# Linear attention: the value and output weights of each head multiplied on the chip, and all heads of a batch summed in one PSUM bank

## The chip, the cores and the metric

The kernel runs on one NeuronCore of a Trainium2 chip. The metric is the device time of one execution in microseconds (us). The core has five engines with queues of their own that run in order and meet through semaphores: TensorE (PE, with its weight loads shown apart as PEld), VectorE (DVE), ScalarE (ACT), GpSimd (POOL) and SyncE (SP). PSUM has eight banks of 512 float32 columns; matmuls write there, and ACT or DVE copy from there to SBUF. In the code `mm(out, a, b)` computes `a` transposed times `b`: `a` is loaded as weights, `b` streams through.

## The reference, cut to what matters

The whole program is a stack of eight sublayers over 4 batches of 512 rows of 128 numbers. Only the first, linear attention with 8 heads, is touched:

```python
def _L0_attn_a_ref(x, Wq, Wk, Wv, Wg, bg, Wo, qk_gain):   # x is layer-normed
    q = (x @ Wq.T).reshape(Bs, Tp, H, DK).transpose(0, 2, 1, 3)
    k = (x @ Wk.T).reshape(Bs, Tp, H, DK).transpose(0, 2, 1, 3)
    v = (x @ Wv.T).reshape(Bs, Tp, H, DV).transpose(0, 2, 1, 3)
    g = jax.nn.sigmoid(x @ Wg.T + bg).transpose(0, 2, 1)
    q, k = _rms_norm(q) * qk_gain, _rms_norm(k)
    ...
    attn = softmax(masked q k^T / sqrt(DK)) inside chunks of 64 rows
    y_in = attn @ v
    state = state * gamma + k^T v         # from chunk to chunk
    y = y_in + q @ state
    ...
    return y.reshape(heads side by side) @ Wo.T   # added to x
```

Since a head's output is a mixing matrix (rows by rows) times its values, and its part of the result is that times its slice of Wo, the product may be bracketed either way.

## The kernel before, in words

The program has eight stages with a barrier of semaphores between them. The stage of the change is `linear_attention`, the first 355 us; each engine has a function of that name that writes its instructions out in a fixed order. There are 32 units of work (4 batches z times 8 heads h, called head n = 8z + h), and a loop over steps t from -4 to 32 in which several heads are in flight: step t does the scores of head t, the mixing of head t-1, the turning (transposing) of q and k of head t+1, and the projections of head t+2.

On PE, step t issues in this order (lines of the profile): `scores(t)` L395 (8 instructions; a float32 matmul of 128 columns is two), `turned_scores(t)` L402 (6), `mix(t-1)` L422 (8), `turn_q(t+1)` L380 (4 transposes), `project_qk(t+2)` L364 (16), `turn_k(t+1)` L387 (4), `turn_probs(t)` L410 (4), `out_rows(t-1)` L432 (8), `project_v(t+2)` L372 (8). Once per batch there follow `turn_x` L328, `gates` L336 and `decays` L348 to L354, in three successive steps.

On ACT, step t issues `exps(t)` L947, `keep_raw(t)`, `keep_y(t-1)`, `keep_q(t+1)`, `squares(t+2)` L976, `keep_k(t+1)`, `keep_probs(t)`, once per batch `log_gates` L932 and L933, then `keep_values(t+2)`, and once per batch `keep_x`. All the "keep" functions are copies from PSUM to SBUF and have the line of the helper, L918.

The value v of a head is projected into PSUM bank 2, and the same bank serves the transposes of q and of k. So `project_v(t+2)` begins with

```python
need(pe, s.a_kT, n)          # n = t+2: keep_k(t+1) has emptied bank 2
```

`mix` computes a head's output transposed (128 value dimensions by 512 rows) in bank 6: the values a_v are the weights, and the mixing matrix a_mt streams in four pieces of 512, 384, 256 and 128 columns. `keep_y` copies it to a_yT, and `out_rows` multiplies by the head's slice of Wo and adds into bank 7 over the eight heads of a batch. After the eighth, `add_rows` on DVE (L1406) adds bank 7 to the residual. Bank 6 also takes, between two heads, the transposed x, the gates and the decays of the next batch, so these and `mix` wait for each other.

The weights arrive by two DMAs at the start; PE waits for the first of them (with a_qkv, a_wo and a_wg) at step -3.

Of the kernel before, what the change touches and what calls it, by code (L numbers as in the profile page):

```python
# [21 lines left out]
P = 128  # L22
# [89 lines left out]
def program(nc, x_in, w_in, c_in, r_in, out, scratch, c_at):  # L112
# [3 lines left out]
    with ExitStack() as ctx:  # L116
# [35 lines left out]
        def carve(n):  # L152
            at = taken[0]
            taken[0] += n
            assert taken[0] <= 24576, taken
            return arena[:, at:at + n]
# [8 lines left out]
        a_yT = carve(2 * 512).rearrange("p (z t) -> p z t", z=2)  # L165
# [85 lines left out]
            a_kt a_kT a_s a_st a_max a_exp a_raw a_sum a_p a_pt a_pT a_cross a_y a_yT a_wo a_add a_v a_vin  # L251
# [52 lines left out]
        def need(eng, sem, n):  # L304

            if n > 0:
                eng.wait_ge(sem, n)
# [5 lines left out]
        def _(pe):  # L313
# [7 lines left out]
            def linear_attention():  # L321

                def turn_x(t):
                    z = (t + 4) // HA
                    pe.wait_ge(gs.ln, z + 1)
                    need(pe, s.a_yT, heads_by(t - 1))
                    for j in range(NT):
                        last = tr(ps[:, 6, j * P:(j + 1) * P], Y[:, NT * z + j, :], ident)  # L328
                    last.then_inc(s.a_xT_ps, 1)

                def gates(t):
                    z = (t + 3) // HA
                    pe.wait_ge(s.a_xT, z + 1)
                    need(pe, s.a_yT, heads_by(t - 1))
                    for j in range(NT):
                        last = mm(ps[:, 6, j * HA:(j + 1) * HA], a_xT[:, z % 2, j * P:(j + 1) * P], W("a_wg"),  # L336
                                  start=True, stop=True)
                    last.then_inc(s.a_gate_ps, 1)

                def decays(t):  # L340
                    z = (t + 2) // HA
                    pe.wait_ge(s.a_decay, z + 1)
                    need(pe, s.a_yT, heads_by(t - 1))
                    log = lambda j, n: a_gate[:, z % 2, j * HA:(j + 1) * HA].unsqueeze(1).broadcast_to([P, n, HA])
                    for i in range(NT - 1):
                        n, at = 2 * (NT - 1 - i), cross_at(i)
                        to = ps[:, 6, HA * at:HA * (at + n)].rearrange("p (n h) -> p n h", h=HA)
                        mm(to, C("cross"), log(i, n), start=i == 0, stop=True, skip_group_check=True)  # L348
                        for j in range(i + 1, NT):
                            k = 2 * (j - i) - 1  # L350
                            last = mm(to[:, k:k + 1], C("half0"), log(j, 1), start=False, stop=True,
                                      skip_group_check=True)
                            if j < NT - 1:
                                mm(to[:, k + 1:n], C("ones"), log(j, n - k - 1), start=False, stop=True,  # L354
                                   skip_group_check=True)
                    last.then_inc(s.a_gsum, 1)
# [11 lines left out]
                def project_v(n):  # L368
                    z, h = n // HA, n % HA
                    need(pe, s.a_kT, n)  # L370
                    for j in range(NT):
                        last = mm(ps[:, 2, j * P:(j + 1) * P], a_xT[:, z % 2, j * P:(j + 1) * P],  # L372
                                  W("a_qkv", 2048 + h * P, 2048 + (h + 1) * P), start=True, stop=True)
                    last.then_inc(s.a_v, 1)
# [38 lines left out]
                def mix(n):  # L413
                    pe.wait_ge(s.a_pT, n + 1)
                    pe.wait_ge(s.a_cross, n + 1)
                    pe.wait_ge(s.a_vin, n + 1)
                    need(pe, s.a_yT, n)
                    pe.wait_ge(s.a_xT, begun(n, -4))
                    pe.wait_ge(s.a_gate_in, begun(n, -3))
                    pe.wait_ge(s.a_gamma, begun(n, -2))  # L420
                    for i in range(NT):
                        last = mm(ps[:, 6, i * P:], a_v[:, n % 4, i, :], a_mt[:, n % 2, i, 0:(NT - i) * P],  # L422
                                  start=i == 0, stop=i == NT - 1, skip_group_check=True)
                    last.then_inc(s.a_y, 1)

                def out_rows(n):
                    z, h = n // HA, n % HA
                    pe.wait_ge(s.a_yT, n + 1)
                    if h == 0:
                        need(pe, s.a_add, z)  # L430
                    for j in range(NT):
                        last = mm(ps[:, 7, j * P:(j + 1) * P], a_yT[:, n % 2, j * P:(j + 1) * P],  # L432
                                  W("a_wo", 128 * h, 128 * h + 128), start=h == 0 and j == 0, stop=h == HA - 1,
                                  skip_group_check=True)
                    last.then_inc(s.a_wo, 1)

                for t in range(-4, HEADS + 1):
# [15 lines left out]
                    if head(t - 1):  # L453
                        out_rows(t - 1)
# [460 lines left out]
        def _(act):  # L915
# [4 lines left out]
            def linear_attention():  # L920

                def keep_x(t):
                    z = (t + 4) // HA
                    act.wait_ge(s.a_xT_ps, z + 1)
                    need(act, s.a_v, HA * (z - 1))
                    copy(a_xT[:, z % 2, :], ps[:, 6, :]).then_inc(s.a_xT, 1)
# [8 lines left out]
                def decays(t):  # L935
                    z = (t + 1) // HA
                    act.wait_ge(s.a_gsum, z + 1)
                    need(act, s.a_cross, HA * (z - 1))
                    act.activation(a_dec[:, z % 2], ps[:, 6, 0:96].rearrange("p (n h) -> p n h", h=HA), ACT.Exp,
                                   scale=-1.0).then_inc(s.a_gamma, 1)  # L940
# [17 lines left out]
                def keep_y(n):  # L958
                    act.wait_ge(s.a_y, n + 1)
                    need(act, s.a_wo, n - 1)  # L960
                    copy(a_yT[:, n % 2, :], ps[:, 6, :]).then_inc(s.a_yT, 1)
# [28 lines left out]
                for t in range(-4, HEADS + 1):  # L990
# [5 lines left out]
                    if head(t - 1):  # L996
                        keep_y(t - 1)
# [6 lines left out]
                    if head(t):  # L1004
                        keep_probs(t)
                    if begins(t, -2):
                        log_gates(t)
# [283 lines left out]
        def _(dve):  # L1291
# [55 lines left out]
            def linear_attention():  # L1347
                stream = lambda z: X[:, NT * z:NT * z + NT, :]

                def add_gate_bias(t):  # L1350
# [4 lines left out]
                    after(tt(g.rearrange("p (j h) -> p j h", j=NT), ps[:, 6, 0:32].rearrange("p (j h) -> p j h", j=NT),  # L1355
# [48 lines left out]
                def add_rows(z):  # L1404
                    dve.wait_ge(s.a_wo, HA * (z + 1))
                    tt(stream(z), stream(z), ps[:, 7, :].rearrange("p (j d) -> p j d", j=NT), ALU.add)\  # L1406
                        .then_inc(s.a_add, 1)
# [777 lines left out]
def heads_by(n):  # L2185

    return min(max(n + 1, 0), HEADS)


# [3 lines left out]


def begun(t, lag):

    return min(max((t - lag) // HA + 1, 0), NB)
# [127 lines left out]
```

## Time and profile before

| what | us |
|---|---|
| median of 3 runs | 2269.24 (2257.24 to 2271.30) |
| the profiled execution, its time | 2261.32 |
| its span from first to last instruction | 2259.5 |
| PE busy in the span | 1630.8 (72%) |
| DVE / ACT / POOL busy | 1318.2 / 1083.2 / 874.8 |

A row of the timeline gives the start, the duration, engine, line, operation and how many instructions of a kind were merged; in brackets stands how long the engine was idle before and who released it. A row of windows gives, for a stretch, the busy time of each engine, the TensorE clock that was granted (1.00 is its higher level, 2.4 GHz, 0.50 its lower, 1.2 GHz), and DMA activity. Matmul ends are modelled; the starts of successive weight loads (PEld) show the pace of PE best.

### The profile page before, as it was taken

What the parts mean: (1) busy time and instruction counts of PE and PEld (TensorE: products, weight loads), DVE (VectorE), ACT (ScalarE), POOL (GpSimd) and SP (SyncE); (2) the same over time, 40 slices, a digit from 0 to 9 for tenths busy, and PEclk for the clock granted to TensorE, in tenths of its full rate; (3) what the DMA queues carried; (4) which work ended last, traced back from release to release, by engine and by line L of the source; (5) the groups of instructions that cost most, each with busy time, mean ns of one, the idle gap of its engine ahead of it and who ended that gap; (6) DMA issues with size and microseconds to landing.
All of it is one profiled execution on the core that took longest, in us unless ns stands there. A gap on an engine that the chain in (4) does not pass through costs nothing. (4 is left out here: it accounts for less than half of the span.)

```text
span 2259.5 us, 37774 instructions
## 1 busy us (share of the span) xinstructions
PE 1630.8 (72%) x13344; PEld 1160.5 (51%) x13344; DVE 1318.2 (58%) x3740; ACT 1083.2 (48%) x2727; POOL 874.8 (39%) x628
## 2 busy tenths in 40 slices
PE   6999996889988568988868998884011166455586
PEld 5888883666666333445436666662010055344464
DVE  3454545886776245567568777752968745433344
ACT  3565664877787245654347778762000022222132
POOL 1232234766665013244366666640544402100102
PEclk9999998999999868998779999997555578777578
DMA  4000000111111000000001111100000001000001
GB/s 178 1 1 1 1 1 12 30 27 24 28 30 22 6 0 1 1 1 2 1 20 27 27 26 29 24 20 5 0 0 0 0 1 38 0 0 0 0 4 53
DMA packets 31073, 36.43 MB, mean 16 GB/s; under 512 B 19120, under 2 KB 21168, under 8 KB 30512
## 3 DMA queue, kind: packets, MB, share of 16 engines
q1 hardware_dynamic: 29872, 32.01, 5.4%
q8 instruction: 106, 1.74, 0.3%
q0 software_dynamic: 1024, 2.10, 0.3%
q14 instruction: 71, 0.58, 0.1%
HBM read 12.08 MB, written 3.15 MB: 7 GB/s over the span
## 5 line engine op out<-in xcount | busy, mean ns | idle before, releaser
L918 ACT ACTIVATE arena<-ps 128x512 f32<-128x512 f32 (+5 forms) x684 | 373.8, 606 | 297.9 <-PE ps L318 143.1
L318 PE MATMUL ps<-consts,arena 128*128 128x128 f32 x416 | 89.1, 362 | 296.4 <-DVEq L1695 139.8
L318 PEld LDWEIGHTS ps<-consts,arena 128*128 128x128 f32 x416 | 61.1, 181 | 328.1 <-DVEq L1695 141.6
L1053 ACT ACTIVATE arena<-arena,g_small 128x128 f32<-128x128 f32 x512 | 199.0, 404 | 0.5
L1153 ACT ACTIVATE arena<-ps 128x320 f32<-128x320 f32 (+4 forms) x256 | 132.5, 561 | 137.4 <-PE ps L676 134.6
L1460 DVE CUSTOM_DVE_ANT_0 arena<-ps,consts,g_ss 128x128 f32<-128x128 f32 x512 | 145.6, 347 | 77.1 <-PE ps L482 72.2
L1962 POOL TENSOR_TENSOR arena<-arena,consts 128x512 f32<-128x512 f32 (+1 forms) x64 | 92.9, 1452 | 194.3 <-ACT arena L1153 194.2
L1983 POOL TENSOR_TENSOR arena<-arena 128x512 f32<-128x512 f32 x64 | 82.1, 1282 | 183.8 <-DVE arena L1468 183.7
L2036 POOL TENSOR_TENSOR arena<-arena 128x2048 f32<-128x2048 f32 x16 | 109.5, 6842 | 99.9 <-DVE arena L1687 99.9
L676 PE MATMUL ps<-arena 32*128 32x160 f32 (+4 forms) x1024 | 119.9, 454 | 21.1 <-ACT arena L1153 10.5
L1879 POOL TENSOR_TENSOR rstd<-rstd,consts 128x4 f32<-128x4 f32 (+2 forms) x16 | 28.8, 1798 | 262.4 <-DVE rstd L1317 219.9
L1467 DVE TENSOR_TENSOR arena<-ps,tabs 128x512 f32<-128x512 f32 x128 | 87.7, 685 | 50.7 <-ACT arena L1022 44.8
L1993 POOL TENSOR_TENSOR g_ss<-g_ss,consts 128x8 f32<-128x8 f32 x64 | 105.4, 1647 | 7.1
L1805 DVE SCALAR_TENSOR_TENSOR arena<-ps,arena 128x128 f32<-128x128 f32 x256 | 72.1, 344 | 61.8 <-PE ps L850 60.3
L1402 DVE TENSOR_REDUCE arena<-arena 128x8 f32<-128x1032 f32 x32 | 39.3, 1228 | 115.7 <-ACT arena L976 115.7
L583 PE MATMUL ps<-arena,weights 128*128 128x512 f32 (+1 forms) x192 | 101.4, 639 | 6.0 <-ACT arena L1082 4.1
L676 PEld LDWEIGHTS ps<-arena 32*128 32x128 f32 x1024 | 60.8, 204 | 87.4 <-ACT arena L1153 53.9
L1996 POOL TENSOR_TENSOR g_ss<-g_ss,consts 128x8 f32<-128x8 f32 x64 | 104.7, 1636 | 0.0
L1053 ACT ACTIVATION_READ_ACCUMULATOR arena<-arena,g_small 128x1 f32 x512 | 103.8, 203 | 0.0
L1909 POOL TENSOR_TENSOR arena<-arena,consts 128x8 f32<-128x8 f32 x32 | 52.6, 1645 | 124.2 <-DVE arena L1402 124.2
L2052 POOL DMA_INDIRECT sorted_rows<-arena,e_idx x32 | 30.9, 967 | 169.6 <-DVE arena L1805 162.3
L1986 POOL TENSOR_TENSOR arena<-arena 128x512 f32<-128x512 f32 x64 | 81.4, 1271 | 38.8 <-issue 35.2
(249 smaller groups left out, 4287.2 us busy)
## 6 DMA issues: line engine op xcount, KB each, us to landing
arena<-arena SPq DMA_DIRECT2D x112, 128.0 KB, 2.3
weights<-in_w SPq DMA_DIRECT2D x1, 5069.0 KB, 24.0
weights<-in_w SPq DMA_DIRECT2D x1, 2052.0 KB, 12.5
arena<-Y SPq DMA_DIRECT2D x16, 128.0 KB
arena<-Y SPq DMA_DIRECT2D x16, 127.0 KB
consts<-in_c SPq DMA_DIRECT2D x1, 1278.0 KB, 8.6
out<-X SPq DMA_DIRECT2D x1, 1024.0 KB, 5.1
sorted_rows<-arena,e_idx POOLq DMA_INDIRECT x32
```

The source lines that it names most:

```text
L318: last = tr(ps[:, bank, j * P:(j + 1) * P], src(j), ident)
L583: mm(ps[0:m, 4 + c % 2, :], W("f_w1", at, at + m), g_hnT, start=True, stop=True)\
L676: last = mm(ps[:, 2 * (st % 2) + hh, 0:n], b_kT[rows, k % 2, r, j * P:(j + 1) * P], b_qT[rows, k % 2, j * P:j * P + n], start=True, stop=True)
L918: copy = lambda o, i: act.activation(o, i, ACT.Copy)
L1053: last = act.activation(g_p[:, n % 2, 4 * hf + i, :], g_sc[:, 4 * hf + i, :], ACT.Exp, scale=-1.0, bias=g_mn[:, h:h + 1], accum_out=g_rs[: ...
L1153: act.activation(b_p[:, U % 2, 2 * gp:2 * gp + 2, at:at + n], ps[:, b:b + 2, 0:n], ACT.Exp, scale=float(HD) ** -0.5).then_inc(s.b_exp, 1)
L1460: last = dve.tensor_tensor_reduce(g_sc[:, 4 * hf + i, :], ps[:, 4 + hf, i * P:(i + 1) * P], C("mask_f" if n % NT else "mask_f0"), g_ss[:, ...
L1467: tt(heads(low[0]), heads(src), table(tabs_at), ALU.mult)
L1962: pool.tensor_tensor(v, v, m.unsqueeze(1).broadcast_to([P, NG, n]), ALU.mult)\
L1993: stepped_after(pool.tensor_tensor(ss[:, 8:16], ss[:, 8:16], C("neghalf", 0, 8), ALU.pow))
L1996: pool.tensor_tensor(ss[:, 0:8], ss[:, 0:8], C("neghalf", 0, 8), ALU.pow).then_inc(gs.root, 1)
L2036: pool.tensor_tensor(c_mix[:, u % 2].rearrange("p (h d t) -> p h d t", h=HB, t=HB), c_e[:, u % 2].unsqueeze(2).broadcast_to(full), vals.un ...
```

## The change

Once, before the first head's values are projected, PE and ACT compute for each head the product a_vo of the transposed value weights and the output weights (`fold_weights`, twice, four heads each, at steps -3 and -2: four transposes into bank 3, a copy on ACT, four matmuls into bank 4, a copy on ACT). `project_v` uses a_vo in place of the value weights. `mix` then makes rows (512 rows by 128 outputs) directly and adds them over the eight heads in bank 6: ten matmuls of 128 by 128 by 128 per head, with the mixing matrix as weights. `keep_y` on ACT and `out_rows` on PE are gone; `add_rows` waits for `mix` and reads bank 6. The transposed x, the gates and the decays move to bank 7.

```diff
+                def fold_weights(half):
+                    for k in range(4):
+                        h = 4 * half + k
+                        last = tr(ps[:, 3, k * P:(k + 1) * P], W("a_qkv", 2048 + h * P, 2048 + (h + 1) * P), ident)
+                    last.then_inc(s.a_wT_ps, 1)
+                    pe.wait_ge(s.a_wT, half + 1)
+                    need(pe, s.a_vo, half)
+                    for k in range(4):
+                        h = 4 * half + k
+                        last = mm(ps[:, 4, k * P:(k + 1) * P], a_wT[:, k, :], W("a_wo", h * P, (h + 1) * P),
+                                  start=True, stop=True)
+                    last.then_inc(s.a_vo_ps, 1)
...
                 def project_v(n):
                     z, h = n // HA, n % HA
                     need(pe, s.a_kT, n)
+                    pe.wait_ge(s.a_vo, h // 4 + 1)
                     for j in range(NT):
                         last = mm(ps[:, 2, j * P:(j + 1) * P], a_xT[:, z % 2, j * P:(j + 1) * P],
-                                  W("a_qkv", 2048 + h * P, 2048 + (h + 1) * P), start=True, stop=True)
+                                  a_vo[:, h, :], start=True, stop=True)
...
                 def mix(n):
+                    z, h = n // HA, n % HA
                     pe.wait_ge(s.a_pT, n + 1)
                     pe.wait_ge(s.a_cross, n + 1)
                     pe.wait_ge(s.a_vin, n + 1)
-                    need(pe, s.a_yT, n)
-                    pe.wait_ge(s.a_xT, begun(n, -4))
-                    pe.wait_ge(s.a_gate_in, begun(n, -3))
-                    pe.wait_ge(s.a_gamma, begun(n, -2))
-                    for i in range(NT):
-                        last = mm(ps[:, 6, i * P:], a_v[:, n % 4, i, :], a_mt[:, n % 2, i, 0:(NT - i) * P],
-                                  start=i == 0, stop=i == NT - 1, skip_group_check=True)
-                    last.then_inc(s.a_y, 1)
-
-                def out_rows(n):
-                    z, h = n // HA, n % HA
-                    pe.wait_ge(s.a_yT, n + 1)
                     if h == 0:
                         need(pe, s.a_add, z)
-                    for j in range(NT):
-                        last = mm(ps[:, 7, j * P:(j + 1) * P], a_yT[:, n % 2, j * P:(j + 1) * P],
-                                  W("a_wo", 128 * h, 128 * h + 128), start=h == 0 and j == 0, stop=h == HA - 1,
-                                  skip_group_check=True)
-                    last.then_inc(s.a_wo, 1)
+                    for i in range(NT):
+                        for j in range(i, NT):
+                            last = mm(ps[:, 6, j * P:(j + 1) * P], a_mt[:, n % 2, i, (j - i) * P:(j - i + 1) * P],
+                                      a_v[:, n % 4, i, :], start=h == i == j == 0, stop=h == HA - 1,
+                                      skip_group_check=True)
+                    last.then_inc(s.a_y, 1)
...
-                    if head(t - 1):
-                        out_rows(t - 1)
+                    if -3 <= t < -1:
+                        fold_weights(t + 3)
                     if head(t + 2):
                         project_v(t + 2)
...
-                def keep_y(n):
-                    act.wait_ge(s.a_y, n + 1)
-                    need(act, s.a_wo, n - 1)
-                    copy(a_yT[:, n % 2, :], ps[:, 6, :]).then_inc(s.a_yT, 1)
+                def fold_weights(half):
+                    act.wait_ge(s.a_wT_ps, half + 1)
+                    need(act, s.a_vo_ps, half)
+                    copy(a_wT, ps[:, 3, :].rearrange("p (h d) -> p h d", h=4)).then_inc(s.a_wT, 1)
+                    act.wait_ge(s.a_vo_ps, half + 1)
+                    copy(a_vo[:, 4 * half:4 * half + 4, :], ps[:, 4, :].rearrange("p (h d) -> p h d", h=4))\
+                        .then_inc(s.a_vo, 1)
...
                     if head(t):
                         keep_probs(t)
+                    if -3 <= t < -1:
+                        fold_weights(t + 3)
                     if begins(t, -2):
                         log_gates(t)
...
                 def add_rows(z):
-                    dve.wait_ge(s.a_wo, HA * (z + 1))
-                    tt(stream(z), stream(z), ps[:, 7, :].rearrange("p (j d) -> p j d", j=NT), ALU.add)\
+                    dve.wait_ge(s.a_y, HA * (z + 1))
+                    tt(stream(z), stream(z), ps[:, 6, :].rearrange("p (j d) -> p j d", j=NT), ALU.add)\
                         .then_inc(s.a_add, 1)
```

`turn_x`, `gates` and `decays` (and the ACT and DVE functions that read them) use bank 7 where they used bank 6, and lose their waits for a_yT; `turn_x` waits for a_gamma of the batch before in its place.

## Rows read from the trace of the kernel before

**Rows 1.** Windows: stretch, its length, busy us of PE, PEld, DVE, ACT, POOL, clock, DMA.
```profile
14.20:46.10 31.90, 26.56 (x156) 24.29 (x157) 9.69 (x30) 13.24 (x27) 6.14 (x5) 0.89 0.41 176
46.10:339.70 293.60, 290.64 (x2032) 255.02 (x2031) 145.28 (x497) 178.20 (x462) 86.07 (x90) 0.98 0.00 1
339.70:356.70 17.00, 12.15 (x73) 9.36 (x71) 3.04 (x15) 5.99 (x16) 3.51 (x8) 1.00 0.00 1
```

**Rows 2.** Timeline of PE's weight loads, one step in the steady part.
```profile
330.83 1.87 PEld L364 LDWEIGHTS ps<-weights,arena 128*128 128x128 f32 x16
332.62 0.47 PEld L387 LDWEIGHTS ps<-consts,arena 128*128 128x128 f32 x4
...
333.49 0.97 PEld L432 LDWEIGHTS ps<-weights,arena 128*128 128x128 f32 x8
334.49 0.97 PEld L372 LDWEIGHTS ps<-weights,arena 128*128 128x128 f32 x8
335.38 0.97 PEld L395 LDWEIGHTS ps<-arena 128*128 128x128 f32 x8
...
337.57 0.30 PEld L422 LDWEIGHTS ps<-arena 128*128 128x128 f32 x2
...
339.73 0.47 PEld L380 LDWEIGHTS ps<-consts,arena 128*128 128x128 f32 x4
```

**Rows 3.** Timeline of ACT in the same step.
```profile
332.93 1.02 ACT L976 ACTIVATE arena<-ps 128x1024 f32<-128x1024 f32 x1 [1.14 <-PE ps L364]
333.85 1.08 ACT L918 ACTIVATE arena<-ps 128x512 f32<-128x512 f32 x2
```

**Rows 4.** Timeline and a window of step 0, which has no out_rows.
```profile
39.35 1.86 PEld L364 LDWEIGHTS ps<-weights,arena 128*128 128x128 f32 x16 [0.24 <-issue]
...
43.00 0.97 PEld L372 LDWEIGHTS ps<-weights,arena 128*128 128x128 f32 x8 [0.78 <-ACT arena L918]
...
42.00:44.00 2.00, 1.46 (x13) 1.22 (x13) 1.23 (x1) 1.44 (x3) 0.14 (x1) 1.00 0.00 0
```

**Rows 5.** Timeline of the start, from the arrival of the weights.
```profile
16.71 1.78 PEld L336 LDWEIGHTS ps<-weights,arena 128*128 128x128 f32 x8 [1.75 <-DMA weights<-in_w]
...
18.37 3.53 PEld L364 LDWEIGHTS ps<-weights,arena 128*128 128x128 f32 x16
...
21.78 1.20 PEld L372 LDWEIGHTS ps<-weights,arena 128*128 128x128 f32 x8
...
22.24 1.02 ACT L976 ACTIVATE arena<-ps 128x1024 f32<-128x1024 f32 x1 [6.24 <-PE ps L364]
23.16 0.22 ACT L932 ACTIVATE arena<-arena 128x32 f32<-128x32 f32 x1
...
24.97 0.30 PEld L348 LDWEIGHTS ps<-arena,consts 128*128 128x128 f32 x2 [1.99 <-ACT arena L933]
```

**Rows 6.** Timeline and windows of two batch borders: decays to the next turn_q.
```profile
185.73 0.30 PEld L348 LDWEIGHTS ps<-arena,consts 128*128 128x128 f32 x2 [1.18 <-ACT arena L933]
...
194.44 0.47 PEld L380 LDWEIGHTS ps<-consts,arena 128*128 128x128 f32 x4
...
267.36 0.30 PEld L348 LDWEIGHTS ps<-arena,consts 128*128 128x128 f32 x2 [1.18 <-ACT arena L933]
...
274.38 0.47 PEld L380 LDWEIGHTS ps<-consts,arena 128*128 128x128 f32 x4
...
189.30:194.40 5.10, 5.10 (x16) 3.25 (x15) 3.37 (x14) 2.03 (x9) 0.90 (x2) 0.67 0.00 0
270.90:274.40 3.50, 3.50 (x17) 2.39 (x16) 3.16 (x14) 2.03 (x9) 0.00 (x0) 1.00 0.00 0
```

**Rows 7.** Timeline of the end of the stage: the last mix, keep_y, add_rows.
```profile
349.99 0.30 PEld L422 LDWEIGHTS ps<-arena 128*128 128x128 f32 x2
...
352.45 0.60 ACT L918 ACTIVATE arena<-ps 128x512 f32<-128x512 f32 x1 [2.51 <-PE ps L422]
...
354.29 0.69 DVE L1406 TENSOR_TENSOR X<-X,ps 128x512 f32<-128x512 f32 x1 [7.13 <-PE ps L432]
```

More of the change, by code:

```diff
@@ L164, in program @@
         a_mt = carve(2 * NT * 640).rearrange("p (z i t) -> p z i t", z=2, i=NT)
-        a_yT = carve(2 * 512).rearrange("p (z t) -> p z t", z=2)
+        a_wT = carve(512).rearrange("p (h d) -> p h d", h=4)
+        a_vo = carve(1024).rearrange("p (h d) -> p h d", h=HA)
         a_xT = carve(2 * 512).rearrange("p (z t) -> p z t", z=2)
@@ L250, in program @@
             a_zero a_xT_ps a_xT a_gate_ps a_gate_in a_decay a_gsum a_gamma a_qk a_sq a_ss a_rn a_qn a_kn a_qt a_qT
-            a_kt a_kT a_s a_st a_max a_exp a_raw a_sum a_p a_pt a_pT a_cross a_y a_yT a_wo a_add a_v a_vin
+            a_kt a_kT a_s a_st a_max a_exp a_raw a_sum a_p a_pt a_pT a_cross a_y a_add a_v a_vin a_wT_ps a_wT a_vo_ps a_vo
             b_zero b_xT_ps b_hT b_lat_ps b_lat_in b_kvq b_ss b_rn b_qn b_rt b_rope b_kr b_tps b_qT_in b_kT_in
@@ L325, in turn_x @@
                     pe.wait_ge(gs.ln, z + 1)
-                    need(pe, s.a_yT, heads_by(t - 1))
+                    need(pe, s.a_gamma, z)
                     for j in range(NT):
-                        last = tr(ps[:, 6, j * P:(j + 1) * P], Y[:, NT * z + j, :], ident)
+                        last = tr(ps[:, 7, j * P:(j + 1) * P], Y[:, NT * z + j, :], ident)
                     last.then_inc(s.a_xT_ps, 1)
@@ L333, in gates @@
                     pe.wait_ge(s.a_xT, z + 1)
-                    need(pe, s.a_yT, heads_by(t - 1))
                     for j in range(NT):
-                        last = mm(ps[:, 6, j * HA:(j + 1) * HA], a_xT[:, z % 2, j * P:(j + 1) * P], W("a_wg"),
+                        last = mm(ps[:, 7, j * HA:(j + 1) * HA], a_xT[:, z % 2, j * P:(j + 1) * P], W("a_wg"),
                                   start=True, stop=True)
@@ L342, in decays @@
                     pe.wait_ge(s.a_decay, z + 1)
-                    need(pe, s.a_yT, heads_by(t - 1))
                     log = lambda j, n: a_gate[:, z % 2, j * HA:(j + 1) * HA].unsqueeze(1).broadcast_to([P, n, HA])
@@ L346, in decays @@
                         n, at = 2 * (NT - 1 - i), cross_at(i)
-                        to = ps[:, 6, HA * at:HA * (at + n)].rearrange("p (n h) -> p n h", h=HA)
+                        to = ps[:, 7, HA * at:HA * (at + n)].rearrange("p (n h) -> p n h", h=HA)
                         mm(to, C("cross"), log(i, n), start=i == 0, stop=True, skip_group_check=True)
@@ L925, in keep_x @@
                     need(act, s.a_v, HA * (z - 1))
-                    copy(a_xT[:, z % 2, :], ps[:, 6, :]).then_inc(s.a_xT, 1)
+                    copy(a_xT[:, z % 2, :], ps[:, 7, :]).then_inc(s.a_xT, 1)
                 def log_gates(t):
@@ L938, in decays @@
                     need(act, s.a_cross, HA * (z - 1))
-                    act.activation(a_dec[:, z % 2], ps[:, 6, 0:96].rearrange("p (n h) -> p n h", h=HA), ACT.Exp,
+                    act.activation(a_dec[:, z % 2], ps[:, 7, 0:96].rearrange("p (n h) -> p n h", h=HA), ACT.Exp,
                                    scale=-1.0).then_inc(s.a_gamma, 1)
@@ L995, in linear_attention @@
                         keep_raw(t)
-                    if head(t - 1):
-                        keep_y(t - 1)
                     if head(t + 1):
@@ L1354, in add_gate_bias @@
                     need(dve, s.a_gsum, z - 1)
-                    after(tt(g.rearrange("p (j h) -> p j h", j=NT), ps[:, 6, 0:32].rearrange("p (j h) -> p j h", j=NT),
+                    after(tt(g.rearrange("p (j h) -> p j h", j=NT), ps[:, 7, 0:32].rearrange("p (j h) -> p j h", j=NT),
                              wide(R("bg"), [P, NT, HA], 1), ALU.add))
@@ L2182, in head @@
     return 0 <= n < HEADS
-def heads_by(n):
-    return min(max(n + 1, 0), HEADS)
 def begins(t, lag):
     return (t - lag) % HA == 0 and 0 <= (t - lag) // HA < NB
-def begun(t, lag):
-    return min(max((t - lag) // HA + 1, 0), NB)
 def cross_at(i):
```

## The prediction

> **What bounds the kernel now.** I read the windows first, to see how much of the time the change can reach. The stage ends near 355 us of a span of 2259.5 us, so everything behind it only slides. From the first mix to the last full step PE is busy 290.6 of 293.6 us at a clock of 0.98, ACT 178.2 us, DVE 145.3 us [rows 1]. That reads as PE-bound, and a change that takes matmuls away looks like a gain. The timeline of one step shows whether this holds at the place where they are taken away.
>
> In a step PE's weight loads follow each other at a fixed pace: project_qk takes 332.62 - 330.83 = 1.79 us for 16 instructions, 0.112 each; turn_k and turn_probs take 0.87 us together; out_rows starts at 333.49 and its 8 loads at 0.111 would end at 334.38, but project_v starts at 334.49 [rows 2]. These 0.11 us are the one place in the step where PE is late. project_v writes bank 2, which keep_k empties. ACT starts the squares of head t+2 at 332.93, as soon as project_qk is done (it had been idle 1.14 us for that), takes 0.92 us to its next start, and then makes two copies from 333.85 in 1.08 us: keep_k, until about 333.85 + 0.54 = 334.39, and keep_probs, until 334.93 [rows 3]. So project_v starts 0.1 us after keep_k ends, and out_rows stands in a gap that PE would have to wait out anyway.
>
> A second place shows this without out_rows. Step 0 has none, since no head is mixed yet. There project_qk starts at 39.35 and project_v at 43.00, 3.65 us later, with 0.78 us of idle that ACT's copy ended [rows 4]. In the steady step it is 334.49 - 330.83 = 3.66 us [rows 2]. With or without the 0.89 us of out_rows the interval is the same.
>
> The circle that sets the step is therefore: project_qk on PE, squares and keep_k on ACT, project_v, scores, turned scores, mix and turn_q on PE, project_qk again.
>
> **The change part by part.**
>
> *out_rows removed (8 instructions per head, 32 heads).* PE loses 8 x 0.111 = 0.89 us per head, 28 us in all. In the steps up to 29 project_v still starts when keep_k has ended, so this becomes 0.89 + 0.11 = 1.00 us of waiting in front of project_v. Worth: 0. Behind project_v nothing moves: scores need keep_probs (about 334.93) and start at 335.38 as before.
>
> *keep_y removed (one copy of 0.60 us per head, 19 us of ACT).* It stands before keep_q, and after both ACT waits for project_qk, 1.14 us idle in front of the squares [rows 3]. That idle grows to about 1.7 us. Worth: 0. If ACT did not wait there, it would be worth up to 0.54 us a step, but the row says it does.
>
> *mix, 20 instructions for 8.* Both stream 2560 columns (2 x 1280). Before, 337.57 to 339.73 = 2.16 us. After, 20 instructions of 128 columns with a load each, the very form of project_qk: 20 x 0.1115 = 2.23 us. mix lies in the circle, so +0.07 per head, for 31 heads +2.2 us. The trace has no row of this mix, so the ends: 20 times the bare column pace, nothing; and 20 x 0.121 (eight loads of L372 in 0.97 us with the whole last load counted) = 2.43, +0.27 per head, +8.4 us. I take +0.07, as L364 and L395 run the same shape from the same memory.
>
> *Waits of mix, turn_x, gates, decays on bank 6 gone; a wait of mix for add_rows at each new batch.* add_rows sits on DVE behind the sums of its step and before the next maxima, as before, and its last matmul comes earlier now (mix instead of out_rows). mix of the new batch comes after scores and turned scores of the next step, some 2 us later. Worth: 0. If add_rows were late, all of PE would stand behind mix; its 0.69 us [rows 7] would be the price, three times.
>
> *fold_weights, first half (step -3).* It comes before the gates and after the weights' DMA, so it delays everything. PE's pace there is (21.78 - 18.37)/16 = 0.21 us per instruction [rows 5]. Four transposes 0.85, ACT's copy 0.60 with about 0.3 us for the two hand-overs, eight matmuls 1.70: from 16.71 to 20.15. The gates then take 18.37 - 16.71 = 1.66, to 21.8. project_qk of head 0 follows. In the trace the pace doubles during L372, at about 22 us (8 loads in 1.20 us), so I give project_qk its full pace: 1.79, to 23.6.
>
> *fold_weights, second half (step -2).* On ACT it stands between the squares of head 0 and the logarithm of the gates, which gate PE's decays. Squares at 23.6 + 0.31 = 23.9 (0.31 as from 332.62 to 332.93), next start 0.92 later at 24.8, copy 0.60, to 25.4; eight matmuls 0.89 and about 0.3 for hand-overs, to 26.6; second copy 0.60, to 27.2; then from the first exponential to the decays 24.97 - 23.16 = 1.81 us [rows 5], of which a table load is most: decays at 29.0 instead of 24.97. Cost: +4.0 us. Upper end: the lower pace until the end of this half, project_qk to 25.2, matmuls 1.70: decays at 31.7, +6.8. Lower end: the clock is granted all through; the window of the start has 0.89 over 31.9 us, so 3.5 us are the most to be had back [rows 1], +0.5.
>
> *The end.* The last mix starts at 349.99; its result was copied at 352.45, multiplied, and added at 354.29 [rows 7]. Now add_rows starts where keep_y did: 354.29 - 352.45 = 1.84 us saved: -1.8.
>
> *The clock at the batch borders.* After decays of the batch that starts at 185.73 the clock was 0.67 over the next 5.1 us, and the way to the next turn_q took 8.71 us; at 267.36 it stayed 1.00, and the same work took 7.02 [rows 6]. A dip costs 1.7 us; the trace has two in three borders. With 1 us more idle per step there may be three, or longer ones; I put 0, with -3.4 and +5.1 as ends.
>
> Sum: +4.0 + 2.2 - 1.8 = +4.4 us. Against the profiled execution's own 2261.3 us that is 2265.7; it lay below the median of the three runs, 2269.2. The four times known (2269.2, 2271.3, 2257.2, 2261.3) have a mean of 2264.8, and I forecast 2264.8 + 4.4 = 2269. That is no change: one per cent, 22.6 us, is about what a measurement here can tell from none.
>
> **The rivals.**
>
> *Faster: PE's saving comes through.* If project_v could start earlier than keep_k's end allows, 29 steps would each gain 0.89 + 0.11 - 0.07, at least 0.82 us: -24 us, with start and end -24 + 4.0 - 1.8 = -22, about 2243. For it: PE's busy share of 99%. Against it: the 0.11 us, and the interval of 3.65 us in a step without out_rows.
>
> *Slower: the clock falls in the pauses.* PE would now stand still for 1.0 us in each step, and the only dips in the steady part follow a pause of 1.18 us and the decays [rows 6]. At a dip a step, 1.7 us each, 28 of them make +47 us, 2316. It decides from about ten more dips on, where the sum passes one per cent. Against it: in step 0 PE paused 0.78 us before project_v and the window around it shows 1.00; in the last 17 us, with PE busy 12.2, the clock also read 1.00 [rows 1, 4]. The Trainium skill (TensorE: Matmul & The Clock Gate, section "A second HAM failure mode: psum-queue depth-cycling") speaks for it: a kernel whose PE idles briefly but often between groups of matmuls had its clock go up and down, and lost throughput by it. By that rule the time would be the 2316 of this rival; the trace agrees at the borders and not at the short pauses.
>
> *Slower by the start.* All upper ends together, 6.8 + 8.4 + 5.1 - 1.8 = +18.5, stay under one per cent.
>
> **How the numbers follow.** The forecast has 0.85, the gain 0.06, the clock 0.09. The forecast's ends are 0.5 + 0 - 1.8 - 3.4 = -5 and +18.5; with the spread of the runs about their mean (-8, +7), and both lower or both upper ends together unlikely, I take 2251 to 2288; the two rivals lie outside with their 0.15. Faster by over 1%: 0.07; within: 0.83; slower: 0.10 (the clock, and a little from the upper end).
>
> **What would show it.** Right: project_v's idle, released by ACT's copy, near 1.0 us in almost every step; 3.66 us from project_qk to project_v as before; the step at 9.41 us for 9.34 (339.73 - 330.39, of which PE is idle 1.0); ACT's idle before the squares at 1.7; decays near 29 us; add_rows right behind the last mix; the stage over at about 359 us. The prediction is wrong if the step falls below 9 us, if the clock between 46 and 340 us falls below 0.95, or if the new mix takes more than 2.4 us.

## The result, and the profile after

The changed kernel takes 2274.41 us (median of 20 runs, 2267.72 to 2285.91), the kernel before, run beside it on the same chip, 2265.97 (20 runs, 2255.56 to 2282.24). The ratio, taken over all runs, is 1.0042 with a 95% interval of 1.0026 to 1.0058: slower by about 9.5 us, between 5.9 and 13.1. The forecast was 4.4 us more, called no change by one per cent. The time lies in its range, but the loss is clear of the noise and twice what its sum said.

The first reading is where in the program the time went. Between the stages SyncE waits for DVE at a barrier, so its longest single waits are the lengths of stages. The wait for the stage of the change, first in the kernel before:

```profile
SPq L2110 <- DVEq L1823: 349.9, 1, 349.9
```

and in the kernel after:

```profile
SPq L2116 <- DVEq L1829: 357.3, 1, 357.3
```

The stage is 7.4 us longer. The next of these waits is 343.9 us in both, two others 29.7 to 29.9 in both. Unchanged code is not always so even: four waits of a late stage add up to 214.5 us before and 226.4 after, but to between 204 and 228 in the profiles of this study, whatever was changed; so nothing is read from them.

The windows of after, cut at the first mix and at the end of the last full step, answer to [rows 1] (columns as there):

```profile
14.20:51.50 37.30, 31.40 (x180) 28.22 (x181) 9.93 (x31) 15.51 (x31) 6.15 (x5) 0.95 0.37 157
51.50:339.60 288.10, 264.76 (x2090) 247.35 (x2089) 140.95 (x482) 158.91 (x419) 83.31 (x87) 0.98 0.01 1
```

PE was busy 290.6 of 293.6 us in the steady part before; now 264.8 of 288.1. PE's idle time in it has gone from 3.0 to 23.3 us, and the granted clock is 0.98 as it was. PE does less and the step is no shorter. The steady step of after, PE's weight loads, answers to [rows 2], and the ACT rows under it to [rows 3]:

```profile
330.63 1.86 PEld L376 LDWEIGHTS ps<-weights,arena 128*128 128x128 f32 x16
332.42 0.47 PEld L400 LDWEIGHTS ps<-consts,arena 128*128 128x128 f32 x4
332.86 0.47 PEld L423 LDWEIGHTS ps<-consts,arena 128*128 128x128 f32 x4
334.29 0.97 PEld L385 LDWEIGHTS ps<-arena 128*128 128x128 f32 x8 [0.96 <-ACT arena L921]
...
337.37 2.31 PEld L435 LDWEIGHTS ps<-arena 128*128 128x128 f32 x20
339.60 0.47 PEld L393 LDWEIGHTS ps<-consts,arena 128*128 128x128 f32 x4
...
332.73 1.02 ACT L982 ACTIVATE arena<-ps 128x1024 f32<-128x1024 f32 x1 [1.19 <-PE ps L376]
333.65 1.08 ACT L921 ACTIVATE arena<-ps 128x512 f32<-128x512 f32 x2
```

Here project_qk is L376, turn_k L400, turn_probs L423, project_v L385, mix L435, turn_q L393. Where out_rows stood there are 0.96 us of idle, ended by ACT's copy (keep_k). From project_qk to project_v it is 334.29 - 330.63 = 3.66 us, to the hundredth as before. The mix takes 339.60 - 337.37 = 2.23 us for its 20 instructions. The step is 9.41 us long.

The start of after, from the arrival of the weights, PE's loads, answers to [rows 5] (L327 and L333 are the transposes and products of fold_weights, L349 the gates, L360 the decays):

```profile
16.99 0.71 PEld L327 LDWEIGHTS ps<-consts,weights 128*128 128x128 f32 x4 [1.71 <-DMA weights<-in_w]
18.79 1.78 PEld L333 LDWEIGHTS ps<-weights,arena 128*128 128x128 f32 x8 [1.09 <-ACT arena L921]
20.45 1.83 PEld L349 LDWEIGHTS ps<-weights,arena 128*128 128x128 f32 x8
22.16 3.53 PEld L376 LDWEIGHTS ps<-weights,arena 128*128 128x128 f32 x16
25.57 0.87 PEld L327 LDWEIGHTS ps<-consts,weights 128*128 128x128 f32 x4
27.59 1.78 PEld L333 LDWEIGHTS ps<-weights,arena 128*128 128x128 f32 x8 [1.15 <-ACT arena L921]
...
32.01 0.30 PEld L360 LDWEIGHTS ps<-arena,consts 128*128 128x128 f32 x2 [0.93 <-ACT arena L936]
...
51.49 2.31 PEld L435 LDWEIGHTS ps<-arena 128*128 128x128 f32 x20
```

The first mix of the kernel before:

```profile
46.08 0.30 PEld L422 LDWEIGHTS ps<-arena 128*128 128x128 f32 x2
```

From the first work on the weights to the first mix it is 51.49 - 16.99 = 34.50 us; in the kernel before it was 46.08 - 16.71 [rows 5] = 29.37. That is +5.1 us. Per instruction, L376 goes at (25.57 - 22.16)/16 = 0.213 us, against 0.112 in the steady step.

The first and the third batch border of after, from the decays to the next turn_q, answer to [rows 6]:

```profile
108.34 0.30 PEld L360 LDWEIGHTS ps<-arena,consts 128*128 128x128 f32 x2 [1.18 <-ACT arena L936]
...
118.74 0.47 PEld L393 LDWEIGHTS ps<-consts,arena 128*128 128x128 f32 x4
...
274.38 0.30 PEld L360 LDWEIGHTS ps<-arena,consts 128*128 128x128 f32 x2 [1.18 <-ACT arena L936]
...
283.15 0.47 PEld L393 LDWEIGHTS ps<-consts,arena 128*128 128x128 f32 x4
```

That is 10.40 and 8.77 us, and the second border has 8.76 (192.18 to 200.94). Before, the three had 10.33 (102.48 to 112.81), 8.71 and 7.02. The short one is gone.

The end of after, PE's last mix and DVE's add_rows, answers to [rows 7]:

```profile
359.21 2.31 PEld L435 LDWEIGHTS ps<-arena 128*128 128x128 f32 x20 [0.92 <-ACT arena L921]
...
361.75 0.69 DVE L1412 TENSOR_TENSOR X<-X,ps 128x512 f32<-128x512 f32 x1 [5.37 <-PE ps L435]
```

add_rows begins 2.54 us behind the last mix; before it was 354.29 - 349.99 = 4.30. 1.76 us are saved.

The parts add up: weights 0.3 us later, start +5.1, 31 steps of 0.07 = +2.2, the borders beyond that +1.7 (27.93 us together for 26.06, less 0.07 of mix at each), end -1.8; together 7.5 of the 7.4 us.

### The profile page after: what moved, and what is told of

Its sections match the earlier page's. It is cut to its first block and busy times, and to the rows that moved or that the text cites. A ratio compares the mean times of both kernels' runs of the same rounds, so it can differ in the third digit from the quotient of the medians.

```text
span 2278.7 us, 37982 instructions
## 1 busy us (share of the span) xinstructions
PE 1628.3 (71%) x13496; PEld 1172.7 (51%) x13496; DVE 1317.4 (58%) x3740; ACT 1070.2 (47%) x2699; POOL 875.9 (38%) x628
## 3 DMA queue, kind: packets, MB, share of 16 engines
q1 hardware_dynamic: 29872, 32.01, 5.4%
## 5 line engine op out<-in xcount | busy, mean ns | idle before, releaser
L921 ACT ACTIVATE arena<-ps 128x512 f32<-128x512 f32 (+4 forms) x656 | 360.4, 606 | 330.7 <-PE ps L319 146.3
```

Of the source, the lines that this page charges most:

```text
L921: copy = lambda o, i: act.activation(o, i, ACT.Copy)
```

## The experiments

**What the fold costs.** The kernel after without fold_weights; project_v takes the value weights again, so the product with the output weights is left out.

```diff
                     need(pe, s.a_kT, n)
-                    pe.wait_ge(s.a_vo, h // 4 + 1)
...
-                                  a_vo[:, h, :], start=True, stop=True)
+                                  W("a_qkv", 2048 + h * P, 2048 + (h + 1) * P), start=True, stop=True)
...
-                    if -3 <= t < -1:
-                        fold_weights(t + 3)
```

> The changed kernel without fold_weights: the values are projected with the value weights alone, so the product with the output weights is left out of the result. If the fold at the start costs what the two traces show between the first mixes (46.08 before, 51.49 after), the first mix stands at about 46.1 us again and the time lies 5.4 us below the changed kernel, within 0.2% of the kernel before. Rival: the excess over my sum arose behind the start (in mix, at the batch borders, in later stages); then first mix moves back, but time stays more than 4 us above the kernel before. Step: 9.41 us in both cases.

Measured: 2259.51 us beside 2262.53, ratio 1.0003 (0.9978 to 1.0028), SyncE's wait 351.4 us. PE's loads of the start:

```profile
16.19 1.78 PEld L349 LDWEIGHTS ps<-weights,arena 128*128 128x128 f32 x8 [1.74 <-DMA weights<-in_w]
...
45.57 2.31 PEld L434 LDWEIGHTS ps<-arena 128*128 128x128 f32 x20
```

29.38 us to the first mix, as in the kernel before (29.37). What stays of the change, the new mix and the removal of out_rows and keep_y, makes no difference that the times can tell (within -5 and +6 us); the step is 9.41 us. The stage is still 1.5 us longer than before (351.4 for 349.9), with 27.90 us at the borders for 26.06. So most of the loss is the start, and not all of it.

**Whether out_rows had been free.** Four products (eight instructions) of out_rows's shape, whose result nobody reads, in the old place ahead of project_v.

```diff
+                def cover(t):
...
+                    for j in range(NT):
+                        mm(ps[:, 7, j * P:(j + 1) * P], a_vo[:, j, :], W("a_wo", 0, P), start=True, stop=True)
...
+                    if head(t - 1) and head(t + 2):
+                        cover(t)
                     if head(t + 2):
```

> The changed kernel with eight matmuls of the old shape of out_rows put back in the old place, in front of project_v, in the steps 1 to 29; their result goes to bank 7 and is not used. If project_v is held up by keep_k and out_rows stood in that gap, step and time do not change: 9.41 us a step, project_v's idle of 0.96 us gone, the time within 3 us of the changed kernel. Rival, PE's work sets the step: 29 x 0.89 = +26 us. On the third dip of the clock: if the pause in front of project_v makes it, the third border is back at about 7.1 us from decays to turn_q; if it is chance, it may stay at 8.8.

Measured: ratio 1.0046 (1.0023 to 1.0069), SyncE's wait 356.7 us. One step, PE's loads (L448 is the added work):

```profile
53.55 1.86 PEld L376 LDWEIGHTS ps<-weights,arena 128*128 128x128 f32 x16
...
56.21 0.97 PEld L448 LDWEIGHTS ps<-weights,arena 128*128 128x128 f32 x8
57.20 0.97 PEld L385 LDWEIGHTS ps<-arena 128*128 128x128 f32 x8
...
62.96 0.64 PEld L376 LDWEIGHTS ps<-weights,arena 128*128 128x128 f32 x5
```

The step is 62.96 - 53.55 = 9.41 us with and without them; project_v stands 3.65 us behind project_qk, and its idle is gone. Eight instructions per head, 29 times, cost nothing. The ways at the borders stay as in after (8.76, 8.76, 10.40): with the pause before project_v filled no short one came back, in three borders.

**Which limit the step has.** project_qk and the squares cut into halves, with turn_k and keep_k between them, so that ACT begins 0.9 us earlier and keep_k no longer waits behind all of the squares. First in the kernel after:

```diff
                     if head(t + 2):
-                        project_qk(t + 2)
+                        project_qk(t + 2, 0)
                     if head(t + 1):
                         turn_k(t + 1)
+                    if head(t + 2):
+                        project_qk(t + 2, 1)
...
                     if head(t + 2):
-                        squares(t + 2)
+                        squares(t + 2, 0)
                     if head(t + 1):
                         keep_k(t + 1)
+                    if head(t + 2):
+                        squares(t + 2, 1)
```

> The changed kernel with the circle shortened: project_qk is split in its q half and its k half with turn_k between them, and ACT's squares likewise, so that keep_k follows the transposes of k some 0.9 us earlier. If the circle project_qk, squares, keep_k, project_v sets the step, it falls from 9.41 to between 8.5 us (all of PE's work without a pause) and 9.0 us (if the scores then wait for keep_probs): -11 to -26 us. Rival: another chain (the sums, roots and normalising on DVE and POOL) stands right behind, and the step stays above 9.3.

Measured: 2245.01 us, ratio 0.9935 (0.9907 to 0.9962) to the kernel before, SyncE's wait 334.4 us. One step, PE's loads (L377 the two halves, L401 turn_k, L424 turn_probs, L386 project_v):

```profile
300.59 0.97 PEld L377 LDWEIGHTS ps<-weights,arena 128*128 128x128 f32 x8
301.61 0.42 PEld L401 LDWEIGHTS ps<-consts,arena 128*128 128x128 f32 x4
302.00 0.97 PEld L377 LDWEIGHTS ps<-weights,arena 128*128 128x128 f32 x8
302.89 0.47 PEld L424 LDWEIGHTS ps<-consts,arena 128*128 128x128 f32 x4
303.33 0.97 PEld L386 LDWEIGHTS ps<-arena 128*128 128x128 f32 x8
...
309.26 0.41 PEld L377 LDWEIGHTS ps<-weights,arena 128*128 128x128 f32 x3
```

project_v now follows without a wait, 2.74 us behind the first half. The step is 309.26 - 300.59 = 8.67 us, 0.74 less, and 31 of these are 22.9 us, which is what the stage loses (357.3 - 334.4; a start shorter by 1.1 us and pauses before the decays longer by 0.5 each about cancel). PE does not quite set the new step alone: it has 0.13 us of waiting left ahead of turn_k, which needs keep_q's copy, and 0.18 ahead of the scores, which need keep_probs's.

The same split in the kernel before, with the same edit:

```diff
-                        project_qk(t + 2)
+                        project_qk(t + 2, 0)
...
+                        project_qk(t + 2, 1)
```

> The kernel before with the same split. There PE has only 0.11 us of pause a step, so if PE and the circle are level before the change, the step falls from 9.34 to about 9.23 us and the time by some 3 us. Rival: the split alone is worth as much as in the changed kernel (11 us or more), and the removal of out_rows has nothing to do with it.

Measured: 2259.53 us, ratio 0.9981 (0.9956 to 1.0007). The mixes of two successive steps:

```profile
45.08 0.30 PEld L423 LDWEIGHTS ps<-arena 128*128 128x128 f32 x2
...
47.68 0.97 PEld L365 LDWEIGHTS ps<-weights,arena 128*128 128x128 f32 x8
48.75 0.42 PEld L388 LDWEIGHTS ps<-consts,arena 128*128 128x128 f32 x4
...
54.45 0.30 PEld L423 LDWEIGHTS ps<-arena 128*128 128x128 f32 x2
...
47.55 1.09 ACT L921 ACTIVATE arena<-ps 128x512 f32<-128x512 f32 x2 [0.44 <-PE ps L423]
```

9.37 us: not shorter than 9.34, though 9.23 was expected. The 0.11 us of waiting before project_v is gone, but the split brings a wait of its own: turn_k (L388) needs bank 2 emptied by keep_q, the second of the two copies that end at 47.55 + 1.09 = 48.64, and so it starts 1.07 us behind the first half of project_qk, whose eight loads take 0.89. SyncE's wait fell by 3.1 us to 346.8, at the start (27.88 us for 29.37) and the borders (24.42 for 26.06) and not in the steps. So four steps stand side by side: 9.34 before, 9.41 after, 9.37 with the split alone, 8.67 with both. In the kernel before, PE's own work (9.34 - 0.11 = 9.23) and the circle through ACT (9.34) were equally long to a tenth of a microsecond. Either edit alone takes away one of two equal limits and gets nothing; both together get 0.7 us a step.

**The fold off the path of the start.** The gates and their logarithm go first, project_qk(0) runs while ACT takes the logarithm, the products of the first half follow it, the decays come ahead of project_v(0), and the second half goes into steps 0 and 1.

```diff
+                    if t == -2:
+                        fold_multiply(0)
+                        decays(t)
+                    if t == 0:
+                        pe.wait_ge(s.a_gamma, 1)
+                        fold_turn(1)
+                    if t == 1:
+                        fold_multiply(1)
                     if head(t + 2):
                         project_v(t + 2)
...
+                    if t == -3:
+                        fold_turn(0)
```

> The changed kernel with the fold out of the way of the gates: the gates and their logarithm come first, the first half's multiplication follows project_qk of head 0, decays stand in front of project_v of head 0, and the second half moves to bank 7 and to steps 0 and 1, where PE pauses in front of project_v. If the place of the fold is what costs 5 us at the start, the first mix comes back from 34.5 us behind the arrival of the weights to between 29.5 and 31, and the time falls by 3.5 to 5 us. Rival: the fold's own work and the lower pace of PE at the start cost as much wherever it stands; then it stays above 33 us. The step stays at 9.41 us.

Measured: 2265.3 us, ratio 1.0002 (0.9976 to 1.0028), SyncE's wait 352.7 us. The start, PE's loads (L352 gates, L327 and L336 fold, L379 project_qk, L363 decays):

```profile
17.08 1.78 PEld L352 LDWEIGHTS ps<-weights,arena 128*128 128x128 f32 x8 [1.74 <-DMA weights<-in_w]
18.60 0.90 PEld L327 LDWEIGHTS ps<-consts,weights 128*128 128x128 f32 x4
19.49 3.54 PEld L379 LDWEIGHTS ps<-weights,arena 128*128 128x128 f32 x16
22.91 1.78 PEld L336 LDWEIGHTS ps<-weights,arena 128*128 128x128 f32 x8
24.61 0.30 PEld L363 LDWEIGHTS ps<-arena,consts 128*128 128x128 f32 x2
...
46.77 2.31 PEld L438 LDWEIGHTS ps<-arena 128*128 128x128 f32 x20
```

The first mix comes 29.69 us after the weights; 4.8 of the 5.1 us are gone, though the same matmuls run. Starts differ between executions: in the six profiles with the fold in its first place this way took 33.4 to 34.8 us, in the four without a fold 27.9 to 30.2, in the four with the fold moved 26.2 to 29.7. So the order is worth some 4 to 5 us. Both moves together, the split and the moved fold:

> The split of project_qk and the moved fold together in the changed kernel. If they are independent, the first stage ends 22.9 + 3.5 to 5 us before the changed kernel's, near 330 us for SyncE's wait (357.3 in the changed kernel, 349.9 before), and the time lies about 1.0% below the kernel before. Rival: with the circle shortened there is no pause left for the second half, so only the first stage's start gains and the step with it loses about 1 us.

Measured: 2237.64 us, ratio 0.9886 (0.9851 to 0.9921), SyncE's wait 332.0 us, step 8.67. The wait is 1 to 2 us longer than was expected, with 29.57 us at the borders for the 27.93 of after. The time beats that of both kernels by more than the interval.

**How much of it is chance.** A second profile of the kernel before and of the kernel after, nothing edited.

> The kernel before, unchanged, for a second profile. If the clock's dips at the batch borders are chance, the three ways from decays to turn_q (10.3, 8.7 and 7.0 us in the first profile) come out in another mixture; if they belong to the kernel, they repeat within 0.3 us each.

> The changed kernel, unchanged, for a second profile. If the third dip is chance, the three ways (10.4, 8.8, 8.8 us) come out in another mixture; if it belongs to the change, all three lie above 8.5 us again. The first mix stands 34 to 35 us behind the arrival of the weights in either case.

Measured: SyncE's wait 349.6 and 356.4 us, a difference of 6.8 for the 7.4 of the first pair. The start took 30.21 and 33.59 us: +3.4 for +5.1. The three borders took 24.42 us together before (8.71, 7.03, 8.68) and 27.90 after (10.39, 8.76, 8.75): +3.5 for +1.9. The unchanged stage of 343.9 us had 343.9 again before and 339.2 after.

The borders can be counted over all profiles. With the old mix, in three profiles (the two of before and the split in it, with pauses of 1.18 and 0.80 us), 3 of 9 borders took 7.0 us and the others 8.7 or more. With the new mix and the pause of 1.18 us or more before the decays, in seven profiles, none of 21 was short. The mean is 74.90 / 9 = 8.32 us before and 197.06 / 21 = 9.38 after, 1.06 us at each border, about 3 us in the stage.

**Whether the pause before the decays makes the dips.** Ten instructions (five products that nobody reads) in the 1.18 us that PE waits there, in the kernel after; then fourteen in the kernel with both moves (a pause of 1.69 us), whose PE then has no pause left at the borders.

```diff
                 def decays(t):
                     z = (t + 2) // HA
+                    if t > 0:
+                        pe.wait_ge(s.a_gate_in, z + 1)
+                        for j in range(5):
+                            mm(ps[:, 7, j % NT * P:(j % NT + 1) * P], a_vo[:, j, :], W("a_wo", 0, P), start=True, stop=True)
```

> The changed kernel with ten matmul instructions (five products of 128 by 128, result unused, 1.1 us) in front of decays at the three borders, where PE waits 1.18 us for the logarithm of the gates. In the profiles so far the clock dipped at all 21 borders with the new mix and at 6 of 9 with the old one. If the pause together with the decays brings the clock down, the ways from decays to turn_q fall from 10.4, 8.8 and 8.8 to about 7.1 us, some 5 to 7 us in all. Rival: the decays alone do it (their matmuls of 8 to 48 columns); then the ways stay at 8.8 or 10.4 and the time does not change.

> The version with the split and the moved fold, with fourteen such instructions (1.55 us of the 1.69 us pause). If the pause brings the clock down, its three ways (8.8, 10.4, 10.4 us) fall to about 7.1 and SyncE's wait from 332.0 to about 324 us; if the decays alone do it, it stays near 332.

Measured: 2263.1 us, ratio 1.0009 (0.9985 to 1.0033), for the first, with borders of 7.10, 8.77 and 8.77 us and a wait of 353.1; 2233.4 us, ratio 0.988 (0.9835 to 0.9926), for the second, with 7.10 at all three and a wait of 321.6. The first half of that spoke against the pause and the second for it, so both were profiled once more, unchanged:

> The kernel of e9_fill profiled a second time. Its first profile had two dips at three borders (7.10, 8.77 and 8.77 us from the decays to the next turn_q) although the 1.18 us pause before the decays was filled; the pause of 0.96 us before project_v, 1.9 us earlier, was still there. If both pauses feed the dip, one filled pause leaves it to chance: one to three of the three borders at 8.7 or more. If the first two dips were accidents and the pause before the decays alone is the cause: three times 7.1.

> The kernel of e10_both_fill profiled a second time. There both pauses are gone at the borders and its first profile had 7.10 us at all three. If the two pauses are the cause: three times 7.1 again, and SyncE's wait for the stage 319 to 325 us. If the three were chance (old mix: three of nine borders without a dip): at least one border at 8.7 or more, and the wait 323 us or more.

Measured: 8.77, 8.76, 8.75 us and a wait of 355.5; 8.77, 7.10, 8.75 and a wait of 327.6. The last border of the second, where PE never stood still, PE's loads (L361 the filling, L367 and L370 the first and last of the decays, L416 scores, L401 turn_q):

```profile
248.16 1.64 PEld L361 LDWEIGHTS ps<-weights,arena 128*128 128x128 f32 x14
249.94 0.30 PEld L367 LDWEIGHTS ps<-arena,consts 128*128 128x128 f32 x2
...
252.39 0.39 PEld L370 LDWEIGHTS ps<-arena,consts 128*128 128x128 f32 x2
252.66 1.83 PEld L416 LDWEIGHTS ps<-arena 128*128 128x128 f32 x8
...
258.69 0.47 PEld L401 LDWEIGHTS ps<-consts,arena 128*128 128x128 f32 x4
```

and two windows there (columns as in [rows 1]):

```profile
245.00:253.00 8.00, 8.00 (x70) 7.82 (x69) 1.23 (x1) 6.12 (x11) 2.22 (x2) 0.97 0.01 2
252.66:256.00 3.34, 3.34 (x13) 2.73 (x13) 1.18 (x9) 0.47 (x2) 0.00 (x0) 0.50 0.00 0
```

The decays go at their usual pace until their last row, and then the scores take twice their time (1.83 us for 0.97), at a granted clock of 0.50. PE was busy for all of the 8 us up to there. So here the clock fell behind the decays without any pause in front of them: a dip does not need one. With the pause filled, 5 of 12 borders were short (1, 3, 0 and 1 of three in the four profiles); with the pause 3 of 30 over both mixes, and with the new mix alone, which is the like to compare, 0 of 21. That leans to the pause having a part, but three of the five stand in one execution, and the counts are too few to call it shown. Why the new mix had no short border in 21 is open.

The filling is not what makes the best time here: its ratio of 0.988 is that of the two moves without it, 0.9886.

## Why the prediction was right or wrong

*What bounds the kernel* was right, and is the point of the case: a PE that was busy 99% of the time, from which 0.89 us a step could be taken without a gain, since out_rows stood in a wait for keep_k. Work of its shape put back cost nothing; with the wait taken away in both kernels, the same removal paid 0.70 us a step (9.37 to 8.67). What I had not said is that the reverse holds too, that removing the wait alone gains nothing (9.37 us).

*Right to 0.04 us:* idle before project_v 0.96 us (1.00 forecast), 3.66 us from project_qk to project_v, the step of 9.41, the mix of 2.23, the end -1.76 (-1.8). The clock held at 0.98 in the steady part. The first half of fold_weights took 20.45 - 16.99 = 3.46 us for the 3.44 worked out.

*A small miss without a price:* ACT's idle before the squares is 1.19 us and not 1.7. With keep_y gone ACT waits elsewhere, 0.95 us ahead of keep_q for turn_q; the idle that I expected in one place stands in another.

*The start, forecast +4.0,* was +5.1 in the first profile and +3.4 in the second, +4.25 in the mean. Its size came out right, but one of its steps was wrong: I gave project_qk of head 0 its full pace (1.79 us), and it took 3.41. The multiplies of the second half went at the low pace as well (29.25 - 27.59 = 1.66 us for 0.89), and the decays began at 32.01, not at 29.0. That was the upper end of the text (31.7 there, though its terms add up to 31.4): counted from the arrival of the weights the decays came 6.8 us later than before, and 5.9 in the second pair. Part came back behind them: from the decays to the first mix it took 19.48 us, before 21.11, and in the second pair 19.49 for 22.05. In the kernel before the granted clock was 0.58 from 25.0 to 29.3 us, where its decays ran; in after it was 1.00 from 32.0 to 34.6, for all of them. The text had no such term. That +4.25 stands so near to +4.0 is luck.

*The step that failed is "the clock at the batch borders: I put 0".* The ways from the decays to the next turn_q grew by 1.9 us in one pair of profiles and 3.5 in the other, 2.5 in the mean without the mix's 0.2. That is nearly all that the sum lacked. The text had the price of a dip and an upper end (+5.1), and took nothing, since the trace of before showed both kinds of border. Carrying the borders of before over, even their mean over both profiles (8.41 us), would have given 0 too; what the runs showed in its place is that the short border, 3 of 9 with the old mix, did not come in 21 with the new one. The cause stays open. The reason that the text gave for more dips, more idle in each step, is not borne out: with that idle filled the borders took 8.76, 8.76 and 10.40 us.

*The last step failed too, from +4.4 us to "no change".* It took one per cent, 22.6 us, for what a measurement can tell from none. Twenty runs of each kernel told 9.5 us to within 3.6, so even a loss of 4.4 us could have shown.

*The sum:* +4.25 + 2.2 - 1.8 + 2.5 (the mean of the two pairs, without the mix's 0.2) = +7.2, as the stages show (+7.4 and +6.8), in place of +4.4. The whole program's +9.5 (5.9 to 13.1) holds that. The 2 us that may be left were not located; stages of unchanged code vary by more.

*The rivals.* That PE's saving comes through fell at the step's 9.41 us. That the clock falls in the pauses fell as well: 0.98 in the steady part with an idle of 0.96 us in each step, and filling that idle changed no step. What the Trainium skill (TensorE: Matmul & The Clock Gate, section "A second HAM failure mode: psum-queue depth-cycling") tells of one kernel, that short and frequent idling cost it clock, is not borne out at these pauses.

## What to carry to other kernels

A busy share near 100% does not say that work on that engine sets the step: look at what starts behind the work to be removed, and if it starts within a tenth of a microsecond of another engine's release, there are two equal limits, and only taking both away pays. One-off preparation belongs behind the first work that gates other engines, in a wait that exists anyway; here the order alone was worth 4 to 5 us for the same matmuls. A term that two of three events show and the third does not varies between executions: read it from more than one, and do not take a change in it for nothing because its ends lie on both sides of nothing.

## What the runs showed that I had not expected

- The clock fell behind the decays (24 small matmul instructions in 2.7 us) at a border where PE had not been idle (above), and read 0.98 over the steady part with 0.96 us of idle in each of some 30 steps.
- The granted clock in the records read 1.00 for the stretch in which L376 went at 0.213 us per instruction, twice its steady 0.112, and for the fold's second products (L333, 1.66 us for 8). Two windows of after there (columns as in [rows 1]; the first is that of L376, the second lies within those products):

```profile
22.10:25.60 3.50, 3.50 (x18) 3.50 (x18) 0.37 (x2) 0.00 (x0) 0.00 (x0) 1.00 1.04 452
28.00:29.00 1.00, 1.00 (x6) 1.00 (x6) 0.38 (x1) 0.00 (x0) 0.47 (x1) 1.00 0.00 0
```

  DMA was at 1.04 in the first and at 0.00 in the second, and the pace was the low one in both, so the low pace does not need DMA traffic beside it. Here the pace of the weight loads tells what PE did, and the clock column does not. Why the column reads 1.00 is open.
- The ways at the borders come in three sizes, 7.0 to 7.1, 8.7 to 8.8 and 10.3 to 10.4 us, and in nothing between.
